# Batch 1's normalised rows made on ScalarE and transposed at step 12; first probability copy behind silu 6; weight high parts two per step

**Profiler page.** How to read it: one execution, slowest core, us unless ns; L and a number is a source line. 1 busy time by engine, 2 the same in 40 slices (tenths; PEclk the granted TensorE clock), 3 DMA queues, 4 the chain that set the end, 5 groups by cost and what they waited for, 6 DMA issues and landing times.

```text
span 97.1 us, 1494 instructions
## 1 busy us (share of the span) xinstructions
PE 88.4 (91%) x426; PEld 70.8 (73%) x426; DVE 67.3 (69%) x183; ACT 62.1 (64%) x130; POOL 65.0 (67%) x76
## 2 busy tenths in 40 slices
PE   5999998999978269999999999999999999999970
PEld 4587987968744157788788887887888878888950
DVE  0387997889969993939996552756966798666031
ACT  3486394996389409965964645395897859872210
POOL 6078766999578905999758456059598498996000
PEclk9999999999999975999999999999999999999999
DMA  2969960000698000000000399000000020000002
GB/s 54 311 177 375 425 286 10 0 0 7 166 348 349 3 0 0 0 0 0 0 2 15 116 327 398 25 0 0 0 0 7 0 108 0 3 0 0 0 18 90
DMA packets 3416, 8.80 MB, mean 91 GB/s; under 512 B 720, under 2 KB 1360, under 8 KB 3280
## 3 DMA queue, kind: packets, MB, share of 16 engines
q1 hardware_dynamic: 3120, 8.49, 24.8%
q10 hardware_dynamic: 288, 0.22, 0.8%
HBM read 8.15 MB, written 0.56 MB: 90 GB/s over the span
## 4 chain that ended last, share of the span: by engine, by line
PE 61%; DVE 1%; ACT 0%; issue 0%; ACTq 0%
PE H1a L759 9%; PE H2a L759 9%; PE H2b L759 8%; PE H1b L759 8%; PE Ya L784 4%; PE Ya L786 4%; PE Ya L788 4%; PE Yb L784 3%; PE Yb L786 3%; PE Yb L788 3%; DVE glu L588 1%; PE Yb L751 1%; PE H1b L788 0%; PE H1b L784 0%; PE H1b L786 0%; PE H1a L794 0%
## 5 line engine op out<-in xcount | busy, mean ns | idle before, releaser
L302 POOL TENSOR_TENSOR hid_lo<-hid,hid_hi 128x512 fp32r<-128x512 f32 x31 | 39.6, 1293 | 15.4 <-ACT hid_hi L443 15.4
L443 ACT ACTIVATE hid_hi<-hid 128x512 fp32r<-128x512 f32 x32 | 19.3, 622 | 1.1 <-DVE hid L595 1.1
L588 DVE TENSOR_TENSOR glu<-silu,H2a 128x512 f32<-128x512 f32 x16 | 11.0, 686 | 10.1 <-ACT silu L437 7.7
L296 POOL TENSOR_TENSOR w_lo<-w_raw,w_hi 128x384 fp32r<-128x384 f32 x16 | 16.0, 1006 | 2.2 <-DVE x_n L542 1.7
L437 ACT ACTIVATE silu<-H1b 128x512 f32<-128x512 f32 x15 | 8.9, 594 | 9.5 <-PE H1b L759 9.5
L588 DVE TENSOR_TENSOR glu<-silu,H2b 128x512 f32<-128x512 f32 x15 | 10.2, 682 | 5.5 <-ACT silu L437 4.7
L437 ACT ACTIVATE silu<-H1a 128x512 f32<-128x512 f32 x16 | 9.5, 593 | 4.7 <-PE H1a L759 4.7
L595 DVE TENSOR_TENSOR hid<-glu,PBa 128x512 f32<-128x512 f32 x16 | 10.9, 681 | 0.7 <-ACT PBa L396 0.6
L595 DVE TENSOR_TENSOR hid<-glu,PBb 128x512 f32<-128x512 f32 x16 | 10.5, 680 | 0.1
L759 PE MATMUL H1a<-x_hi,w_hi 128*128 128x512 f32 (+1 forms) x17 | 6.9, 408 | 1.2 <-ACT x_hi L378 0.6
L759 PE MATMUL H1b<-x_hi,w_hi 128*128 128x512 f32 (+1 forms) x16 | 6.4, 399 | 1.0 <-DVE glu L588 1.0
(11 more groups left out here) (217 smaller groups left out, 210.0 us busy)
## 6 DMA issues: line engine op xcount, KB each, us to landing
spread_b<-scratch SPq DMA_DIRECT2D x5, 512.0 KB, 5.2
w_raw<-weights SPq DMA_DIRECT2D x3, 768.0 KB, 6.3
spread_b<-scratch SPq DMA_DIRECT2D x1, 1024.0 KB, 7.2
w_raw<-weights SPq DMA_DIRECT2D x2, 384.0 KB, 3.9
x_in<-x SPq DMA_DIRECT2D x2, 256.0 KB, 3.6
spread_b<-scratch SPq DMA_DIRECT2D x2, 256.0 KB, 3.7
out<-x_n SPq DMA_DIRECT2D x1, 256.0 KB, 2.0
out<-x_n SPq DMA_DIRECT2D x2, 128.0 KB, 1.7
```

The source lines that it names most:

```text
L296: pool.tensor_tensor(out=w_lo[:, h], in0=w_raw[:, h], in1=w_hi[:, h], op=ALU.subtract).then_inc(s_wlo, 1)
L302: pool.tensor_tensor(out=hid_lo[:, s % RING], in0=hid[:, s % SHORT], in1=hid_hi[:, s % RING], op=ALU.subtract).then_inc(s_hlo, 1)
L443: act.activation(hid_hi[:, s % RING], hid[:, s % SHORT], ACT.Copy).then_inc(s_hhi, 1)
L588: dve.tensor_tensor(glu[:, s % RING], silu[:, s % SHORT], H2[bank_of(s)][:], ALU.mult).then_inc(s_glu, 1)
```

**Timings so far.**

| | before |
|---|---|
| median of 3 runs | 99.31 us (98.8 to 100.21) |
| profiled execution | 98.89 us, span 97.1 us |
| TensorE (PE) busy | 88.4 us, 91% |
| VectorE (DVE) busy | 67.3 us, 69% |
| ScalarE (ACT) busy | 62.1 us, 64% |
| GpSimd (POOL) busy | 65.0 us, 67% |
| mean granted TensorE clock | 0.981 |

**Reference program.**

```python
x = x + tanh(g_xattn) * attention(layernorm(x), ctx)   # 2 batches, 512 tokens, 128 wide, 77 keys
n = layernorm(x)
scores = einsum('btd,ed->bte', n, gate_w)              # 8 experts
top, idx = top_k(scores, 2); probs = softmax(top)
total_probs = sum(one_hot(idx, 8) * probs[..., None], axis=-2)
h1, h2 = split(einsum('btd,ehd->bteh', n, w12))        # 256 hidden channels each
hidden = silu(h1) * h2
y = sum(total_probs[..., None] * einsum('bteh,edh->bted', hidden, w3), axis=-2)
x = x + tanh(g_ffn) * y
```

**Patch.** VectorE no longer makes `x2_n` of batch 1: it makes minus mean times `rstd` for the four tiles in one instruction at step 8, and ScalarE makes the four tiles at steps 9 and 10. The transposes, gate scores, best two and probabilities of batch 1 move to later steps. The first `bring` copies and `hid` products come one step later. Weight high parts on ScalarE come two per step from step 3. `eps` becomes a constant of a VectorE instruction, the gate weight pair is made later on GpSimd, the four scores of batch 1 are issued together, and two half-width matmuls of step 2 are issued ahead of the loop. Cut to its core:

```diff
 
-    if s < 5:
+    if s < 6:
         return 0
-    if s <= 7:
-        return {5: 1, 6: 2, 7: 4}[s]
+    if s <= 8:
+        return {6: 1, 7: 3, 8: 5}[s]
     if s <= 16:
...
 
+def high_weights_done(s):
+
+    if s < 3:
+        return HIGH_BY_POOL[-1] + 1
+    return min(2 * s + 4, HALVES)
+
+
 def bring_step(g):
 
-    late = {0: 5, 1: 6, 2: 7, 8: 20, 9: 22, 10: 23, 11: 24, 12: 25, 13: 26, 14: 28, 15: 30}
+    late = {0: 6, 1: 7, 2: 8, 3: 9, 8: 20, 9: 22, 10: 23, 11: 24, 12: 25, 13: 26, 14: 28, 15: 30}
     return late.get(g, 2 * g + 2)
...
 
-            gate_w = par_b[:, C_GATE:C_GATE + E]
-            pool.wait_ge(s_par_b, 16)
-            pool.tensor_copy(gate_pair[:, 0], gate_w).then_inc(s_gp, 1)
-            pool.wait_ge(s_gp, 1)
-            pool.tensor_tensor(out=gate_pair[:, 1], in0=gate_w, in1=gate_pair[:, 0], op=ALU.subtract).then_inc(s_gp, 1)
             power(0, 0, slice(0, T))
...
             pool.tensor_scalar(half_gate[:, 1:2], gates[:, 1:2], -0.5, None, ALU.mult).then_inc(s_gp, 1)
+            gate_w = par_b[:, C_GATE:C_GATE + E]
+            pool.wait_ge(s_par_b, 16)
+            pool.tensor_copy(gate_pair[:, 0], gate_w).then_inc(s_gp, 1)
+            pool.wait_ge(s_gp, 3)
+            pool.tensor_tensor(out=gate_pair[:, 1], in0=gate_w, in1=gate_pair[:, 0], op=ALU.subtract).then_inc(s_gp, 1)
             for h in range(3, 11):
...
                 act.activation(half_tanh[:, b], diff[:, b], ACT.Tanh, scale=-0.5).then_inc(s_gap, 1)
-                act.wait_ge(s_gp, 4)
+                act.wait_ge(s_gp, 2)
                 act.wait_ge(s_gap, b + 1)
...
                         hidden_high(j)
-                if 5 + s < HALVES and 5 + s not in HIGH_BY_POOL:
-                    w_high(5 + s)
+                for h in range(high_weights_done(s - 1), high_weights_done(s)):
+                    w_high(h)
                 if s >= 9:
...
                         hidden_high(j)
-                if s == 9:
+                if s in (9, 10):
+                    act.wait_ge(s_nmr, 1)
+                    for i in range(2 * (s - 9), 2 * (s - 9) + 2):
+                        act.activation(x2_n[:, 1, i], x2[:, 1, i], ACT.Identity, bias=shift_n[:, i:i + 1],
+                                       scale=rstd[:, 3, i:i + 1]).then_inc(s_xn, 1)
+                if s == 13:
                     x2_high(1, 2, slice(0, TOK))
-                if s == 12:
+                if s == 15:
                     gap(1)
...
                 all_noted()
-                dve.tensor_tensor(var_eps[:, k, which_tiles], moments[:, k, which_tiles, 1], eps[:, which_tiles],
-                                  ALU.add).then_inc(s_var, 1)
+                dve.tensor_scalar(var_eps[:, k, which_tiles], moments[:, k, which_tiles, 1], EPS, None, ALU.add).then_inc(s_var, 1)
 
...
 
-            def normalise(b, which_tiles):
-                dve.wait_ge(s_rstd, 5 if b else 3 + which_tiles.start // 2)
-                for i in range(which_tiles.start, which_tiles.stop):
-                    dve.tensor_scalar(x2_n[:, b, i], x2[:, b, i], moments[:, B + b, i, 0:1], rstd[:, B + b, i:i + 1],
+            def normalise_half(half):
+                dve.wait_ge(s_rstd, 3 + half)
+                for i in range(2 * half, 2 * half + 2):
+                    dve.tensor_scalar(x2_n[:, 0, i], x2[:, 0, i], moments[:, B, i, 0:1], rstd[:, B, i:i + 1],
                                       ALU.subtract, ALU.mult).then_inc(s_xn, 1)
...
             dve.tensor_scalar(wq_centred[:], par_q[:], wq_sum[:], None, ALU.add).then_inc(s_wq, 1)
-            dve.wait_ge(s_const, 4)
             variances(0, all_tiles)
...
             all_noted()
-            normalise(0, HALF_TILES[0])
+            normalise_half(0)
             part_stats(B, 2, x2[:, 0, 2])
...
             top_tiles(1, HALF_TILES[0], links[0])
-            normalise(0, HALF_TILES[1])
-            dve.wait_ge(s_sim, 6)
+            normalise_half(1)
             sim_tile(1, 2)
...
             scores_0()
-            dve.wait_ge(s_const, 5)
+            dve.wait_ge(s_const, 4)
 
...
                     hidden_step(j)
-                if s == 6:
-                    normalise(1, all_tiles)
-                if s == 9:
+                if s == 8:
+                    dve.wait_ge(s_rstd, 5)
+                    dve.scalar_tensor_tensor(out=shift_n[:], in0=moments[:, B + 1, :, 0], scalar=-1.0, in1=rstd[:, B + 1],
+                                             op0=ALU.mult, op1=ALU.mult).then_inc(s_nmr, 1)
+                if s == 13:
                     x2_low(1, 2, slice(0, TOK))
-                if s == 11:
+                if s == 15:
                     best_two(1)
-                if s == 12:
                     places(1)
-                if s == 13:
+                if s == 16:
                     probabilities(1)
...
                 for part, ready in enumerate((s_h1, s_h2)):
-                    up_part(s, part, False, x2_hi, start=True)
-                    up_part(s, part, False, x2_lo)
-                    up_part(s, part, True, x2_hi, stop=True).then_inc(ready, 1)
+                    rest = slice(0, TOK)
+                    if s == 2 and part == 1:
+                        up_part(s, part, True, x2_hi, HALF_COLS[0], stop=True)
+                        rest = HALF_COLS[1]
+                    up_part(s, part, False, x2_hi, rest, start=True)
+                    up_part(s, part, False, x2_lo, rest)
+                    up_part(s, part, True, x2_hi, rest, stop=True).then_inc(ready, 1)
 
...
             pe.wait_ge(s_xc, 2)
-            score(1, 0)
-            score(1, 1).then_inc(s_sim, 1)
+            for i in range(T):
+                last = score(1, i)
+            last.then_inc(s_sim, 1)
 
...
                 up_part(1, part, False, x2_lo, first, stop=True)
-            pe.wait_ge(s_top, T + 1)
-            score(1, 2)
-            score(1, 3).then_inc(s_sim, 1)
+
+            pe.wait_ge(s_whi, 2)
+            up_part(2, 1, False, x2_hi, first, start=True)
+            up_part(2, 1, False, x2_lo, first)
             x2_transpose(0, 2)
...
                     down(j).then_inc(s_y, 1)
-                if s == 8:
+                if s == 12:
                     for i in range(T):
...
                     last.then_inc(s_x2t, 1)
-                if s == 10:
+                if s == 14:
                     pe.wait_ge(s_xlo, 3)
-                    pe.wait_ge(s_gp, 2)
+                    pe.wait_ge(s_gp, 4)
                     gate_scores().then_inc(s_gsc, 1)
```

More of the change, by code:

```diff
@@ L111, in build @@
         minus_half = sb("minus_half", [P, T])
-        eps = sb("eps", [P, T])
         table_load = sb("table_load", [P, T])
@@ L135, in build @@
         e_row = sb("e_row", [P, B, T, J])
+        shift_n = sb("shift_n", [P, T])
         e_sum = sb("e_sum", [P, T])
@@ L217, in build @@
         s_et, s_ec, s_o = sem("exp_transposed_psum"), sem("exp_columns_ready"), sem("attended_psum")
-        s_xn, s_gsc = sem("x2_normed_ready"), sem("gate_scores_psum")
+        s_xn, s_nmr, s_gsc = sem("x2_normed_ready"), sem("minus_mean_rstd_ready"), sem("gate_scores_psum")
         s_x2t, s_xhi, s_xlo = sem("x2_transposed_psum"), sem("x2_hi_ready"), sem("x2_lo_ready")
@@ L275, in _ @@
                                pattern=[[-1, P]], channel_multiplier=1).then_inc(s_const, 1)
-            pool.memset(eps[:], EPS).then_inc(s_const, 1)
             pool.iota(number[:], pattern=[[0, T], [0, 2], [1, E]], base=0, channel_multiplier=0,
```

**After the run.** The kernel now needs 5.6% less time.

The kernel now takes 93.59 us in the median of 10 runs (93.13 to 94.06), against 99.11 us before (98.6 to 100.42, 10 runs). The ratio is 0.9444 with a 95% interval of 0.9408 to 0.948: 5.5 us less. The profiled execution took 93.8 us, its span is 92.0 us, and the mean granted clock is 1.0 in place of 0.981.

A forecast was written before the change was run, and what follows sets the result against it. TensorE was taken to set the end, its matmul stream dense except between 28 and 40 us. Removing 0.96 + 2.53 + 1.69, or 5.2 us, less 0.5 us of new waits, plus 0.3 us back, nets 5.0 us: 94.3 us, range 93.0 to 96.2.

The forecast's parts named there:

- 5.2 us of waits and clock removed: TensorE between 28 and 40 us: 0.96 us before step 8, 2.53 us idle from 30 to 36, 1.69 us of lowered clock.
- 0.5 us of new waits: ScalarE gets four tiles at steps 9 and 10 and two weight copies, so silu 7 comes late: 0.5 us lost.
- 0.3 us back: Issuing two matmuls of step 2 early was to give about 0.3 us back.
- VectorE's four normalised tiles of batch 1: On VectorE, 4.39 us with step 7's glu behind them; TensorE idle 1.14 + 1.39 us from 30 to 36 us.
- The first copy: ScalarE stood 1.59 us for a DMA before silu 6, so the glu came late and TensorE waited 0.96 us before step 8.
- The clock: After TensorE's idle time, granted clock 0.66 for 4 us and 0.89 for 3 us, costing 1.36 + 0.33 us; should go.
- batch 1's later chain: Probabilities three steps later; with an overfull ScalarE at steps 8 to 10, the way to 101 us; slower by over 2%: 0.04.
- the two waits: TensorE's 0.96 us before step 8 and 1.14 + 1.39 us idle from 30 to 36 us; both should go.
- The wait of ScalarE for the spread probabilities: At step 20, ScalarE waits in order some 2 us for spread copies, about what TensorE's two-step lead covers.

**Why the prediction was right.**

**The time.** 94.3 us was forecast, in a range of 93.0 to 96.2; the kernel took 93.59 us. The main cause is that batch 1's four normalised tiles no longer stand on VectorE, where GpSimd's instructions held them up: with them put back there alone, the kernel took 97.32 us. Forecast were 5.2 us of waits and clock removed, 0.5 us of new waits and 0.3 us back. That the sum came so close is in part luck, as two of its terms were too small and partly offset each other (see the small terms below).

**The tiles were the main cause.** The prediction said that VectorE's four normalised tiles of batch 1, 4.39 us where two of the same shape took 0.60, held back the product (`glu`) behind which TensorE waited for step 9. In the kernel before TensorE stood mostly one place earlier, at the transposes of these tiles: 2.14 of its 2.53 us of idle time, against 0.36 us at the product. That the transposes now come later did not by itself remove the wait: with the transposes left at step 12, the tiles put back on VectorE and all else as after the change, the tiles took 4.25 us, TensorE stood 2.96 us at the product and its granted clock was 0.73 in the mean of 36 to 40 us; the kernel took 97.32 us, 3.7 us above the 93.59 us of the kernel after. The prediction gave no reason for the 4.39 us. The runs did: with GpSimd held still, and nothing else changed in the kernel before, the same four instructions took 1.11 us. The 0.60 us for two tiles are of the same kind: there, in batch 0, the kernel before makes GpSimd wait until the tiles are made. In the kernel before, one tile passed at the end of each of four GpSimd instructions of 0.98 to 1.29 us. The Trainium skill, SBUF — State Buffer, "Who interferes with whom", says that `tensor_scalar` on VectorE can enter a mode with two ports, of which one pair is GpSimd's too, and that whoever issues first keeps the pair for its whole instruction while the other fully blocks. The trace agrees for VectorE as the one that waits: the fourth tile's transpose began at 34.36 us, 0.14 us after the fourth GpSimd instruction ended. That GpSimd is blocked by a tile does not show there: its four instructions followed each other without a pause.

**The first copy.** The prediction priced its place in front of silu 6 at the 0.96 us that TensorE waited before step 8. With the early place put back alone into the kernel after, the waits before steps 8 and 9 were 1.34 and 0.72 us, and the kernel took 94.59 us: 1.0 us more. The price was right, the way to it was not: the waits add up to 2.06 us, and from the start of step 9 to that of step 15 the kernel then took 13.96 us in place of 15.11, as GpSimd was no longer the engine that set the pace there.

**The clock.** The prediction counted 1.69 us for the stretch at a granted clock of 0.66 and 0.89 after the idle time, and let it vanish with that. In the profiled execution of the kernel after the clock is 1.00 in every window. It fell in the runs in which TensorE still stood for long, to these means over 4 us, each a mix of its two levels: 0.73 with the tiles back on VectorE and a wait of 2.96 us, 0.58 with GpSimd held in the kernel before and a wait of 1.46 us at the gate scores, and 0.57 with only the first copy later in the kernel before and a wait of 1.9 us there. One run of the kernel before showed a mean clock of 1.0 and still took 100.04 us; what held it up is not known.

**What the sum left out.** The prediction treated the move of batch 1's later chain (transposes, gate scores, probabilities) only as a risk. The gate scores' part of that move is part of the gain. Holding GpSimd in the kernel before freed the tiles, yet brought only 1.8 us (97.48 us): TensorE then waited 1.46 us at step 10 for the low rows that the gate scores read, and its clock fell to 0.58 for 4 us. With the rows, gate scores and probabilities moved from steps 9 to 13 to steps 13 to 16 as well, and the transposes left where they were, the kernel took 95.35 us, TensorE did not wait at the gate scores and the clock stayed at 1.00 there. The change makes the same move; the kernel after with the gate scores back at step 10 was not run.

**The small terms, and the luck.** The prediction put the two waits at their idle time, 0.96 + 2.53 us. Steps 7 and 8 took 8.01 us before and 2.83 after, and some 0.4 us of the difference is the four transposes, which now stand at step 12: the waits were worth about 4.8 us, an estimate from the step starts. The 0.5 us of new waits, expected because silu 7 comes late behind two weight copies, did not come there: step 9 followed step 8 at 1.42 us. Larger losses came elsewhere: 0.27 us at the gate scores of step 14, and a pace set by GpSimd, 2.24 in place of 2.11 us a step from 30 to 40 us. Together they cost about 1.15 us, an estimate, as the kernel after took 15.11 us from step 9 to step 15 and the kernel with the early first copy 13.96. The wait of ScalarE for the spread probabilities was put at some 2 us and was 1.07 us, without idle time on TensorE. From batch 0's first normalised tile to step 3, the stretch with the two early matmuls, the time fell from 8.14 to 7.70 us, 0.44 us where 0.3 us was expected; the scores moved there too, and which of the two did it was not tried. The first tile of that execution started 0.66 us later, which hides it in the span.

**Shares.** Undone alone in the kernel after, the tiles cost 3.7 us and the first copy 1.0 us, 4.7 of the 5.5 us. These are not sums that hold in any order: made alone in the kernel before, freeing the tiles brought 1.8 us and the later first copy 1.1 us, as TensorE then waited at the gate scores. The rest was not isolated.

**What to carry to other kernels.**

Where an instruction takes several times as long as the same shape elsewhere in the same trace, lay the other engines' instructions over it: if its pieces end where another engine's instructions end, it is waiting inside its busy time, and moving it to an engine that does not share the path, or into a pause of the other, is worth what stands behind it in order. Then follow the freed time to the next fixed place in the list of the bound engine: the same tiles freed at step 8 brought 1.8 us while the gate scores stayed at step 10, and 3.7 us with them at step 14.

**What the runs showed that was not expected.**

A very small instruction was held up too. The new `shift_n` instruction on VectorE has only four elements a partition, and took 1.04 us where GpSimd's low part ran from 32.58 to 33.89 us, and 0.38 us in the run of the kernel after with the first copy back in front of silu 6, where it ended at 34.35 us and GpSimd's instruction at 34.33. It reads two operands from SBUF; the same section of SBUF — State Buffer in the Trainium skill says that such an instruction contends with a GpSimd instruction that reads SBUF, and the trace agrees, as it ended at 33.90 us.

TensorE's clock did not fall after every wait. In that same run it stayed at 1.00 through waits of 1.34 and 0.72 us before steps 8 and 9. In the kernel before with GpSimd held it fell after one wait of 1.46 us, which the eight short matmuls of the gate scores followed, 0.9 us of them; in one of the four runs of that kernel it did not fall. What tells these apart the runs do not show.
